# All down products token-major, shares applied behind them: a post-norm attention and expert block on eight cores

## The chip, the cores and the metric

The kernel runs on the eight cores of one Trainium2 chip, each on 512 of the 4096 tokens. No core waits for another. The time is that of the slowest core, in device microseconds (us). Per core there are TensorE (PE in the profile, its weight loads PEld), VectorE (DVE), ScalarE (ACT), GpSimd (POOL) and SyncE (SP), which issues most transfers.

## The reference

```python
x = _layernorm(x + attention(x, w_qkv, w_out))          # 16 heads of 8, sequence 1024
logits = einsum('bsh,eh->bse', x, router_w)             # 8 experts
weights, indices = top_k(softmax(logits), 2)
weights = weights / (weights.sum(-1) + 1e-06)
gate, up = split(einsum('bsh,ehi->bsei', x, w13), 2)    # inner width 256
y = einsum('bsei,eih->bseh', silu(gate) * up, w2)
out = _layernorm(x + (y_sel * weights).sum(axis=2))     # the two experts taken
```

All data are fp32. Every expert is computed for every token; a token's share is zero for the six experts that it did not take.

## The kernel before

A core's 512 tokens are two groups (`g`) of 256, each two tiles (`t`) of 128. Attention runs first, in 64 entries of a hand-written order. Its last two entries overlap the first expert's products.

The expert stage has 16 steps, `f = g * 8 + e`: all eight experts for group 0, then for group 1. In step `f` TensorE makes `gate(f)` and `up(f)` (six matmuls of 256 columns each, three passes over weights and tokens split in two parts) into one of three double banks, and then `down(f - 4)` (`DLAG = 4`). ScalarE makes `silu(f)`, VectorE multiplies by up (`up_times(f)`, L1030), and two steps later by the share of each token (`share_times(f - 2)`, L1039), which gives `hT[f]` with the inner width on partitions and tokens along the columns.

`down(f)` (L655) holds `w2` in the array and streams `hT`, so its result is feature-major, 128 features by 256 tokens. The eight products of a group add up in one half of the bank `psO`; the sum is opened by two identity matmuls that bring in x1 in two parts (L651, L652). fp32 matmuls show as two records each. The product of the last expert (`last_down`, L607) is token-major already: `hT` is the weight and `w2` streams; to it the sum of the other seven, turned by the identity (L610), is added. Group 0's sum is copied by ScalarE (`copy_y`) and turned by TensorE (`turn_y`, L597), and then normalised.

Since `hT` has tokens along the columns, a token's share must stand along the columns of every partition. For that the 16 rows of shares are turned (`turn_shares`, L591), copied out (L964, L793), stored to DRAM and read back with a broadcast over 128 partitions (`spread_shares` in SP's queue), once per group.

The shares of group 1 come from steps within the expert stage: `turn_x1(1)` and `route(1)` on TensorE, `rank_logits(1)` and `mark_taken(1)` on VectorE in step 5, the router's exponential on ScalarE behind `silu(6)` (with a table load before and after it), and `share(1)` on VectorE in step 6 (L981 to L990). All engines take their instructions in the order written.

Of the kernel before, what the change touches and what calls it, by code (L numbers as in the profile page):

```python
# [18 lines left out]
F32 = mybir.dt.float32  # L19
# [8 lines left out]
P = 128  # L28
# [45 lines left out]
FIRST_SHARES = 2  # L74
# [6 lines left out]
SLAG = 2  # L81
# [79 lines left out]
def post_ln_block(nc, head_rows, xT, xres, w_qkv, w_out, router_t, w13, w2, out):  # L161
    share_scratch = nc.dram_tensor("share_scratch", (GROUPS, NX * GT, P), F32).ap()

    with ExitStack() as ctx:
# [48 lines left out]
        x1_sb = sb("x1_sb", [P, GT, E])  # L213
# [10 lines left out]
        shares = sb("shares", [P, P // GT, GT])  # L224
        shares_sb = sb("shares_sb", [NX * GT, P])
        share_in = sb("share_in", [P, GROUPS, NX, G])
# [10 lines left out]
        yT_sb = sb("yT_sb", [P, G])  # L237
# [6 lines left out]
        psY = [psO[:, g * G:(g + 1) * G] for g in range(GROUPS)]  # L244
        y_turned_in = [[psM[:, t * P:(t + 1) * P] for t in range(GT)], [psB[(STEPS - 3 + t) % BUFFERS][:, 0:P] for t in range(GT)]]
# [26 lines left out]
        gates_ready, shares_turned = sem("gates_ready"), sem("shares_turned")  # L272
        shares_copied, shares_stored = sem("shares_copied"), sem("shares_stored")
        shares_in = [[sem(f"shares_in{g}_{piece}") for piece in range(2)] for g in range(GROUPS)]
        dve_step = sem("dve_step")

        gate_ready, up_ready, silu_done, up_used = sem("gate_ready"), sem("up_ready"), sem("silu_done"), sem("up_used")
        h_done = sem("h_done")
        y_ready, y_copied, y_turned = sem("y_ready"), sem("y_copied"), sem("y_turned")
# [43 lines left out]
        def _(sp):  # L323
# [23 lines left out]
            def spread_shares(g):  # L347

                sp.wait_ge(shares_copied, g + 1)
                sp.dma_start(share_scratch[g], shares_sb[:, :]).then_inc(shares_stored, 16)  # L350
                sp.wait_ge(shares_stored, (g + 1) * 16)
                for piece, (first, last) in enumerate(((0, FIRST_SHARES), (FIRST_SHARES, NX))):
                    row = share_scratch[g:g + 1, first * GT:last * GT, :].rearrange("o r p -> o (r p)")
                    sp.dma_start(share_in[:, g, first:last, :].rearrange("p e t -> p (e t)"),
                                 row.to_broadcast([P, (last - first) * G])).then_inc(shares_in[g][piece], 16)

# [27 lines left out]
            for g in range(GROUPS):  # L384
                spread_shares(g)
            for g in range(GROUPS):
# [6 lines left out]
        def _(pool):  # L393
# [10 lines left out]
            for e in range(NX):  # L404
                nc.gpsimd.memset(expert[:, e:e + 1], float(e))
            nc.gpsimd.memset(shares[:, :, :], 0.0).then_inc(constants_ready, 1)
# [33 lines left out]
        def _(pe):  # L440
# [134 lines left out]
            def turn_x1(g):  # L575
                take_misc(x1T_ready, g + 1)
                pe.wait_ge(x1_ready, g + 1)
                for t in range(GT):
                    last = nc.tensor.transpose(psM[:, t * P:(t + 1) * P], x1_sb[:, t, :], ident[:, :])
                last.then_inc(x1_turned, 1)  # L580
# [6 lines left out]

            def turn_shares(g):
                take_misc(shares_copied, g + 1)
                pe.wait_ge(gates_ready, g + 1)  # L590
                nc.tensor.transpose(psM[:, 0:P], shares[:, :, :].rearrange("p e t -> p (e t)"), ident[:, :]).then_inc(shares_turned, 1)  # L591

            def turn_y():
                take_misc(out_ready, 1)
                pe.wait_ge(y_copied, 1)
                for t in range(GT):
                    nc.tensor.transpose(y_turned_in[0][t], yT_sb[:, t * P:(t + 1) * P], ident[:, :]).then_inc(y_turned, 1)  # L597

            def last_down():

                f = STEPS - 1
                pe.wait_ge(h_done, f + 1)
                pe.wait_ge(up_used, f)
                pe.wait_ge(out_copied, PGS)
                for t in range(GT):
                    for blk in range(BLOCKS):
                        nc.tensor.matmul(y_turned_in[1][t], hT[:, f % HBUF, blk, t * P:(t + 1) * P], w2_sb[:, f % NX, blk, :], start=(blk == 0), stop=False)  # L607
                pe.wait_ge(y_copied, 2)
                for t in range(GT):
                    nc.tensor.matmul(y_turned_in[1][t], yT_sb[:, t * P:(t + 1) * P], ident[:, :], start=False, stop=True).then_inc(y_turned, 1)  # L610

# [28 lines left out]
            def up(f):  # L640

                need(pe, up_used, f - BUFFERS + 1)
                gate_or_up(f, 1).then_inc(up_ready, 1)

            def down(f):

                g, e = divmod(f, NX)
                y_bank = psY[g]
                if e == 0:
                    need(pe, y_copied, g)  # L650
                    nc.tensor.matmul(y_bank, ident_r[:, :], x1T_hi[:, g, :], start=True, stop=False)  # L651
                    nc.tensor.matmul(y_bank, ident_r[:, :], x1T_lo[:, g, :], start=False, stop=False)  # L652
                pe.wait_ge(h_done, f + 1)
                for blk in range(BLOCKS):
                    last = nc.tensor.matmul(y_bank, w2_sb[:, e, blk, :], hT[:, f % HBUF, blk, :], start=False,  # L655
                                            stop=(f in (NX - 1, STEPS - 2) and blk == BLOCKS - 1))
                last.then_inc(y_ready, 1)

            for n in range(-AHEAD, ENTRIES + LAG):
# [27 lines left out]
                if n == AT_SHARES:  # L687
                    turn_shares(0)
# [5 lines left out]
            for f in range(1, STEPS + DLAG - 1):  # L694
# [16 lines left out]
                if f == NX - 1:  # L711
                    turn_shares(1)
                if f == NX + 5:
                    turn_y()
            last_down()

        @block.scalar
        def _(act):
# [71 lines left out]
            def copy_shares(g):  # L790
                act.wait_ge(shares_turned, g + 1)
                need(act, shares_stored, g * 16)
                nc.scalar.copy(shares_sb[:, :], psM[0:NX * GT, 0:P]).then_inc(shares_copied, 1)  # L793

# [34 lines left out]
            def copy_y(g):  # L829
                act.wait_ge(y_ready, (g + 1) * NX - g)  # L830
                need(act, y_turned, g * GT)
                nc.scalar.copy(yT_sb[:, :], psY[g]).then_inc(y_copied, 1)

            for f in range(STEPS):
# [5 lines left out]
                if f == NX - 1:  # L840
                    copy_shares(1)
                if f == 6:
                    router_exps(1)
                if f == NX + 3:
                    copy_y(0)
            copy_y(1)

        @block.vector
        def _(dve):
# [86 lines left out]
            def norm1(g):  # L936
                need(dve, x1_turned, g)
                for t in range(GT):
                    n = g * GT + t
                    last = nc.vector.tensor_scalar(x1_sb[:, t, :], res_sb[:, t, :], moment[:, n, 0:1], var[:, 0, n:n + 1],  # L940
# [20 lines left out]

            def keep_shares():
                dve.wait_ge(shares_turned, 1)
                nc.vector.tensor_copy(shares_sb[:, :], psM[0:NX * GT, 0:P]).then_inc(shares_copied, 1)  # L964
# [12 lines left out]
            def share(g):  # L977
# [11 lines left out]
                need(dve, shares_turned, g)  # L989
                nc.vector.tensor_tensor(shares[:, 0:NX, :].rearrange("p e t -> p t e"), taken[:, :, 0, :], taken[:, :, 1, :],  # L990
                                        ALU.add).then_inc(gates_ready, 1)

            for n in range(-AHEAD, ENTRIES):
# [29 lines left out]
                if n == AT_SHARES:  # L1023
                    keep_shares()

            def up_times(f):
                dve.wait_ge(silu_done, f + 1)
                dve.wait_ge(up_ready, f + 1)
                silu = silu_sb[:, f % SILUS]
                nc.vector.tensor_tensor(silu, psB[f % BUFFERS][:, BANK:2 * BANK].rearrange("p (b t) -> p b t", b=BLOCKS), silu, ALU.mult).then_inc(up_used, 1)  # L1030

            def share_times(f):
# [5 lines left out]
                need(dve, y_ready, f - HBUF + 1)  # L1038
                nc.vector.tensor_tensor(hT[:, f % HBUF], silu_sb[:, f % SILUS], share_in[:, g, e, :].unsqueeze(1).to_broadcast([P, BLOCKS, G]),  # L1039
                                        ALU.mult).then_inc(h_done, 1)  # L1040

            def norm2(g):
                dve.wait_ge(y_turned, (g + 1) * GT)
                for t in range(GT):
                    n = (GROUPS + g) * GT + t
                    last = nc.vector.tensor_scalar(out_sb[:, g, t, :], y_turned_in[g][t], moment[:, n, 0:1], var[:, 0, n:n + 1],
# [3 lines left out]
            def statistics2(g):  # L1050
                for t in range(GT):
                    dve.wait_ge(y_turned, g * GT + (t + 1 if g else GT))
                    statistics(GROUPS + g, y_turned_in[g][t], t)
# [78 lines left out]
```

## Time and profile before

| what | value |
|---|---|
| median of 3 runs | 157.11 us (156.71 to 157.39) |
| the profiled execution | 156.82 us as a time, its span 155.0 us |
| spans of the eight cores | 154.3 to 155.0 us |
| TensorE, VectorE, ScalarE busy | 141.9, 119.9, 99.5 us |

The span is from the first to the last instruction on the slowest core. Times of instructions count from its start. A busy TensorE is not TensorE at its peak, since matmuls are pipelined and their ends are modelled: the distance between starts says what one costs in a stream.

### The profile page before, as it was taken

To read this page: it belongs to the slowest core of one execution; us is meant where nothing else is said; L and a number is where in the kernel's file an instruction comes from. 1 tells how busy PE (TensorE), PEld (TensorE's weight loads), DVE (VectorE), ACT (ScalarE), POOL (GpSimd) and SP (SyncE) were. 2 spreads that over 40 slices of the span, in tenths; PEclk is the share of its full clock that TensorE was granted. 3 is DMA by queue.
4 is the path that set the end of the run, shared out by engine and by line. 5 is a ranking of instruction groups with operands and counts; after the bars stand their busy time and mean duration, and the time that the engine had idled before them with its cause. 6 is when DMAs were issued, how large, how long until landed. Compare 5 with 4: busy or idle time off the path is not lost.

```text
span 155.0 us, 4277 instructions; the slowest of 8 cores (154.3 to 155.0 us)
## 1 busy us (share of the span) xinstructions
PE 141.9 (92%) x1776; PEld 98.2 (63%) x1776; DVE 119.9 (77%) x215; ACT 99.5 (64%) x149; POOL 25.7 (17%) x36
## 2 busy tenths in 40 slices
PE   0788979999999999999999999999999999999960
PEld 0332646555665655665655666576899999999850
DVE  4059989998989989989999999762079895466763
ACT  3345458898898898888888788878732672323100
POOL 8913600330330232030000001010001100001010
PEclk9999999999999999999999999999999999999996
DMA  4581357364164400000000000000640002700000
GB/s 101 117 171 34 87 133 154 97 165 104 32 160 106 102 7 0 5 1 5 0 5 1 4 3 5 0 5 2 82 193 0 6 0 30 243 4 0 0 34 34
DMA packets 6290, 8.64 MB, mean 56 GB/s; under 512 B 992, under 2 KB 3776, under 8 KB 6272
## 3 DMA queue, kind: packets, MB, share of 16 engines
q1 hardware_dynamic: 5888, 7.99, 20.9%
q10 hardware_dynamic: 384, 0.40, 1.1%
q8 instruction: 14, 0.23, 0.6%
q14 instruction: 4, 0.03, 0.1%
HBM read 6.30 MB, written 0.28 MB: 42 GB/s over the span
## 4 chain that ended last, share of the span: by engine, by line
PE 71%; issue 11%; ACT 8%; DMA 4%; DVE 3%; POOL 1%; POOLq 0%; DVEq 0%; ACTq 0%
PE psO L515 19%; PE wide L499 12%; PE wide L480 10%; ACT probs L759 5%; PE psO L655 5%; PE wide L614 5%; PE wide L616 4%; PE wide L615 4%; DMA w_qk_sb<-w_qkv 2%; PE psM L556 2%; DMA KX<-k_parts 2%; PE psM L550 1%; PE psO L445 1%; PE psM L445 1%; PE psO L455 1%
## 5 line engine op out<-in xcount | busy, mean ns | idle before, releaser
L867 DVE TENSOR_REDUCE maxima<-wide 128x2 f32<-128x1024 f32 x64 | 77.4, 1221 | 5.6 <-PE wide L480 4.4
L759 ACT ACTIVATE probs<-wide 128x1024 f32<-128x1024 f32 x64 | 65.3, 1022 | 11.3 <-PE wide L499 9.4
L515 PE MATMUL psO<-probs,VX 128*32 128x128 f32 x1024 | 41.2, 279 | 0.1
L480 PE MATMUL wide<-KX,QX 32*128 32x512 f32 x128 | 31.7, 493 | 2.8 <-DVE KX L857 1.1
L515 PEld LDWEIGHTS psO<-probs,VX 128*32 128x32 f32 x1024 | 24.1, 109 | 13.7 <-issue 11.1
L499 PE MATMUL wide<-QX,KX 32*128 32x256 f32 x256 | 32.1, 328 | 0.0
L499 PEld LDWEIGHTS wide<-QX,KX 32*128 32x128 f32 x256 | 18.9, 183 | 10.9 <-issue 8.9
L827 ACT ACTIVATE silu_sb<-wide 128x512 f32<-128x512 f32 x16 | 9.6, 598 | 17.2 <-PE wide L616 17.1
L614 PE MATMUL wide<-x1T_hi,w_hi 128*128 128x256 f32 x64 | 20.6, 322 | 0.0
L616 PE MATMUL wide<-x1T_hi,w_lo 128*128 128x256 f32 x64 | 18.1, 283 | 0.0
L615 PE MATMUL wide<-x1T_lo,w_hi 128*128 128x256 f32 x64 | 18.1, 283 | 0.0
L480 PEld LDWEIGHTS wide<-KX,QX 32*128 32x128 f32 x128 | 11.8, 181 | 10.0 <-ACT probs L759 3.0
L416 POOL TENSOR_TENSOR w_lo<-w_in,w_hi 128x512 fp32r<-128x512 f32 x8 | 10.2, 1274 | 39.8 <-ACT w_hi L753 39.8
L1030 DVE TENSOR_TENSOR silu_sb<-wide,silu_sb 128x512 f32<-128x512 f32 x16 | 10.9, 689 | 7.5 <-PE wide L616 7.5
L655 PE MATMUL psO<-hT,w_sb 128*128 128x256 f32 x60 | 14.9, 378 | 0.0
L422 POOL TENSOR_TENSOR var<-moment,minus_half 128x2 f32<-128x2 f32 x4 | 2.8, 695 | 67.0 <-DVE moment L915 67.0
L614 PEld LDWEIGHTS wide<-x1T_hi,w_hi 128*128 128x128 f32 x64 | 12.2, 190 | 0.9 <-issue 0.6
L615 PEld LDWEIGHTS wide<-x1T_lo,w_hi 128*128 128x128 f32 x64 | 12.2, 191 | 0.2
L616 PEld LDWEIGHTS wide<-x1T_hi,w_lo 128*128 128x128 f32 x64 | 12.2, 190 | 0.0
L655 PEld LDWEIGHTS psO<-hT,w_sb 128*128 128x128 f32 x60 | 10.4, 190 | 1.0
L1039 DVE TENSOR_TENSOR hT<-silu_sb,share_in 128x512 f32<-128x512 f32 x16 | 11.1, 705 | 0.0
L445 PE MATMUL psO<-xT_sb,w_rows_sb 128*128 128x512 f32 x2 | 2.1, 1142 | 4.8 <-ACT w_rows_sb L727 4.8
(118 smaller groups left out, 108.3 us busy)
## 6 DMA issues: line engine op xcount, KB each, us to landing
w_in<-w SPq DMA_DIRECT2D x8, 256.0 KB, 3.3
share_in<-share_scratch SPq DMA_DIRECT2D x2, 768.0 KB, 7.3
w_sb<-w SPq DMA_DIRECT2D x8, 128.0 KB, 4.4
KX<-k_parts SPq DMA_DIRECT2D x3, 256.0 KB, 4.5
xT_sb<-xT SPq DMA_DIRECT2D x2, 256.0 KB, 3.4
share_in<-share_scratch SPq DMA_DIRECT2D x2, 256.0 KB, 4.8
QX<-q_parts SPq DMA_DIRECT2D x3, 128.0 KB, 2.4
KX<-k_parts ACTq DMA_DIRECT2D x2, 128.0 KB, 2.6
```

What stands on the lines that cost most here:

```text
L416: nc.gpsimd.tensor_tensor(w13_lo[:, e, :], w13_in[:, e % WBUF, :], w13_hi[:, e, :].bitcast(F32), ALU.subtract).then_inc(w_split, 1)
L480: last = nc.tensor.matmul(target[:, head * BANK:(head + 1) * BANK], QX[rows, at, token:token + P], KX[rows, at, half * BANK:(half + 1) * B ...
L499: last = nc.tensor.matmul(target[:, head * BANK + k * G:head * BANK + (k + 1) * G], KX[rows, at, keys], QX[rows, at, g * G:(g + 1) * G], s ...
L515: last = nc.tensor.matmul(psO[at:at + VCOLS, pg % 2 * P:(pg % 2 + 1) * P], VX[:, j * KT + k, 2 * pair + head, :], probs[:, n % PBUF, head ...
L614: nc.tensor.matmul(target, high, high_t, start=True, stop=False)
L615: nc.tensor.matmul(target, high, low_t, start=False, stop=False)
L616: return nc.tensor.matmul(target, low, high_t, start=False, stop=True)
L655: last = nc.tensor.matmul(y_bank, w2_sb[:, e, blk, :], hT[:, f % HBUF, blk, :], start=False, stop=(f in (NX - 1, STEPS - 2) and blk == BLO ...
L759: nc.scalar.activation(probs[:, n % PBUF].rearrange("p h t -> p (h t)"), wide[buffer_of("scores", n)][:, :], ACT.Exp, scale=SCALE).then_in ...
L867: nc.vector.tensor_reduce(maxima[:, pg % 2, half, :, tile], wide[buffer_of("maxima", m)][:, :].rearrange("p (h k) -> p h k", h=2), AX_X, A ...
L1030: nc.vector.tensor_tensor(silu, psB[f % BUFFERS][:, BANK:2 * BANK].rearrange("p (b t) -> p b t", b=BLOCKS), silu, ALU.mult).then_inc(up_us ...
L1039: nc.vector.tensor_tensor(hT[:, f % HBUF], silu_sb[:, f % SILUS], share_in[:, g, e, :].unsqueeze(1).to_broadcast([P, BLOCKS, G]), ALU.mult ...
```

## The change

Every down product is made in the form of `last_down`: `hT` is the weight, `w2` streams, and the result is 128 tokens by 128 features for each tile. `hT` no longer holds the share; `up_times` writes it directly. For each step and tile VectorE then computes `y_sb = bank * share + y_sb` in one instruction (`add_expert`), with the share as a scalar per partition; for a group's first expert it adds to x1 in place of `y_sb`. It stands in the step's round behind `up_times(f)` and what else that round has: `add_expert(f - 4, t)`.

The products go to `psO`, from product 9 on to `psM` when `f` is odd; the second tile of product 15 goes to a double bank. TensorE waits, ahead of `down(f)`, for the adds of `f - 1` up to product 9, and of `f - 2` from there.

Removed are the turning, copying, storing and broadcasting of shares, the identity products of x1, the turning and copying of y, and `share_times`. The norm of group 0 moves from behind all steps to step 14, and both norms read `y_sb` in SBUF. GpSimd no longer clears the padded `shares` tile.

```diff
-        psY = [psO[:, g * G:(g + 1) * G] for g in range(GROUPS)]
+        def y_bank(f, t):
+            if f == STEPS - 1 and t == GT - 1:
+                return psB[(STEPS - 3) % BUFFERS][:, 0:P]
+            return (psM if f > NX and f % 2 == 1 else psO)[:, t * P:(t + 1) * P]
...
             def down(f):
-                g, e = divmod(f, NX)
-                y_bank = psY[g]
-                if e == 0:
-                    need(pe, y_copied, g)
-                    nc.tensor.matmul(y_bank, ident_r[:, :], x1T_hi[:, g, :], start=True, stop=False)
-                    nc.tensor.matmul(y_bank, ident_r[:, :], x1T_lo[:, g, :], start=False, stop=False)
+                e = f % NX
+                if f == 0:
+                    pe.wait_ge(out_copied, PGS)
                 pe.wait_ge(h_done, f + 1)
-                for blk in range(BLOCKS):
-                    last = nc.tensor.matmul(y_bank, w2_sb[:, e, blk, :], hT[:, f % HBUF, blk, :], start=False,
-                                            stop=(f in (NX - 1, STEPS - 2) and blk == BLOCKS - 1))
-                last.then_inc(y_ready, 1)
+                if f == NX + 1:
+                    pe.wait_ge(ranked_ready, GROUPS)
+                need(pe, y_added, (f if f <= NX + 1 else f - 1) * GT)
+                for t in range(GT):
+                    for blk in range(BLOCKS):
+                        last = nc.tensor.matmul(y_bank(f, t), hT[:, f % HBUF, blk, t * P:(t + 1) * P], w2_sb[:, e, blk, :],
+                                                start=(blk == 0), stop=(blk == BLOCKS - 1))
+                    last.then_inc(y_ready, 1)
...
+            def add_expert(f, t):
 
                 g, e = divmod(f, NX)
-                if e in (0, FIRST_SHARES):
-                    dve.wait_ge(shares_in[g][0 if e == 0 else 1], 16)
-                dve.wait_ge(up_used, f + 1)
...
+                dve.wait_ge(y_ready, f * GT + t + 1 if f == STEPS - 1 else (f + 1) * GT)
+                if e == 0:
+                    settle()
+                else:
+                    dve.wait_ge(y_added, (f - 1) * GT + t + 1)
+                former = x1_sb if e == 0 else y_sb
+                nc.vector.scalar_tensor_tensor(out=y_sb[:, g, t, :], in0=y_bank(f, t), scalar=shares[:, g, e, t:t + 1],
+                                               in1=former[:, g, t, :], op0=ALU.mult, op1=ALU.add).then_inc(y_added, 1)
...
             normalize(QUADS - 1)
-            for f in range(STEPS):
-                up_times(f)
+            for f in range(STEPS + DLAG):
+                if f < STEPS:
+                    up_times(f)
...
                 if f == 6:
                     share(1)
-                if f >= SLAG:
-                    share_times(f - SLAG)
+                if f >= DLAG:
+                    for t in range(GT):
+                        add_expert(f - DLAG, t)
                 if f == 5:
                     rank_logits(1)
                     mark_taken(1)
-                if f == NX + 5:
+                if f == NX + DLAG:
                     statistics2(0)
-            for f in range(STEPS - SLAG, STEPS):
-                share_times(f)
-
-            inverse_root(2)
-            norm2(0)
+                if f == NX + DLAG + 2:
+                    inverse_root(2)
+                    norm2(0)
+
             statistics2(1)
```

On VectorE, in step 6, the order before around the second group's shares is this (each row is line, operation, what it writes and reads, and what it waits for):

```order
L1030 TENSOR_TENSOR silu_sb<-wide,silu_sb 128x512 [waits up_ready,silu_done]
L981 TENSOR_TENSOR weight<-prob 128x2 [waits router_exp]
L982 TENSOR_REDUCE weight<-prob 128x2
L983 SCALAR_TENSOR_TENSOR weight<-weight 128x2 [waits dve_step]
L984 RECIPROCAL weight<-weight 128x2 [waits dve_step]
L985 TENSOR_TENSOR taken_weight<-prob,weight 128x4 [waits dve_step]
L987 TENSOR_TENSOR taken<-taken,taken_weight 128x16 [waits dve_step]
L987 TENSOR_TENSOR taken<-taken,taken_weight 128x16
L990 TENSOR_TENSOR shares<-taken 128x2x8 [waits shares_turned,dve_step]
L1039 TENSOR_TENSOR hT<-silu_sb,share_in 128x512 [waits up_used]
L1030 TENSOR_TENSOR silu_sb<-wide,silu_sb 128x512 [waits up_ready,silu_done]
```

And in the change, at the same place of VectorE, with the lines of the changed file:

```order
L958 TENSOR_TENSOR hT<-wide,silu_sb 128x512 [waits y_ready,up_ready,silu_done]
L913 TENSOR_TENSOR weight<-prob 128x2 [waits router_exp]
L914 TENSOR_REDUCE weight<-prob 128x2
L915 SCALAR_TENSOR_TENSOR weight<-weight 128x2 [waits dve_step]
L916 RECIPROCAL weight<-weight 128x2 [waits dve_step]
L917 TENSOR_TENSOR taken_weight<-prob,weight 128x4 [waits dve_step]
L919 TENSOR_TENSOR taken<-taken,taken_weight 128x16 [waits dve_step]
L919 TENSOR_TENSOR taken<-taken,taken_weight 128x16
L921 TENSOR_TENSOR shares<-taken 128x2x8 [waits dve_step]
L970 SCALAR_TENSOR_TENSOR y_sb<-psO,shares,y_sb 128x128 [waits y_added,y_ready] x2
L958 TENSOR_TENSOR hT<-wide,silu_sb 128x512 [waits y_ready,up_ready,silu_done]
```

The product with the share of expert 4 (L1039) is gone from behind `share(1)`; the two adds of expert 2 stand there.

On TensorE, in step 7, the down product of expert 3 stood so before, at the end of the step:

```order
L615 MATMUL wide<-x1T_lo,w_hi 128x256
L616 MATMUL wide<-x1T_hi,w_lo 128x256
L655 MATMUL psO<-hT,w_sb 128x256 [waits h_done]
L655 MATMUL psO<-hT,w_sb 128x256
L591 MATMUL psM<-ident,shares 128x128 [waits gates_ready,ranked_ready]
L614 MATMUL wide<-x1T_hi,w_hi 128x256 [waits silu_done,x1T_split]
L615 MATMUL wide<-x1T_lo,w_hi 128x256
```

And in the change, at the same place of TensorE:

```order
L573 MATMUL wide<-x1T_lo,w_hi 128x256
L574 MATMUL wide<-x1T_hi,w_lo 128x256
L614 MATMUL psO<-w_sb,hT 128x128 [waits y_added,h_done]
L614 MATMUL psO<-w_sb,hT 128x128 x3
L572 MATMUL wide<-x1T_hi,w_hi 128x256 [waits silu_done,x1T_split]
L573 MATMUL wide<-x1T_lo,w_hi 128x256
```

The transpose of shares is gone, the product is four matmuls of 128 columns in place of two of 256, and it waits for adds too.

## Rows read from the trace of the kernel before

**Rows 1.** The page's first line: the span and the cores.
```profile
span 155.0 us, 4277 instructions; the slowest of 8 cores (154.3 to 155.0 us)
```

**Rows 2.** By stretch: length, PE, PEld, DVE, ACT, POOL busy, clock, DMA.
```profile
118.00:144.00 26.00, 26.00 (x185) 24.72 (x184) 18.83 (x51) 10.24 (x18) 1.43 (x2) 1.00 0.16 42
```

**Rows 3.** Timeline, a regular round: start, duration, engine, line, operation, count.
```profile
130.62 1.03 PE L655 MATMUL psO<-hT,w_sb 128*128 128x256 f32 x4
131.60 0.28 PE L615 MATMUL wide<-x1T_lo,w_hi 128*128 128x256 f32 x1
132.92 1.03 PE L655 MATMUL psO<-hT,w_sb 128*128 128x256 f32 x4
130.89 0.69 DVE L1030 TENSOR_TENSOR silu_sb<-wide,silu_sb 128x512 f32<-128x512 f32 x1 [1.01 <-PE wide L616]
131.50 0.68 DVE L1039 TENSOR_TENSOR hT<-silu_sb,share_in 128x512 f32<-128x512 f32 x1
```

**Rows 4.** Timeline, the end of the stream and what follows it.
```profile
144.87 3.62 PE L655 MATMUL psO<-hT,w_sb 128*128 128x256 f32 x16
...
148.33 1.05 PE L607 MATMUL wide<-w_sb,hT 128*128 128x128 f32 x8
...
149.22 0.61 PE L610 MATMUL wide<-ident,yT_sb 128*128 128x128 f32 x4
149.64 0.52 DVE L903 BATCH_NORM_STATS2 stats<-wide 128x6 f32<-128x128 f32 x2 [0.78 <-PE wide L610]
150.20 0.25 DVE L909 BATCH_NORM_AGGREGATE moment<-stats 128x2 f32<-128x6 f32 x2
```

**Rows 5.** Timeline, TensorE: identity products, and behind the transposes.
```profile
118.11 0.28 PE L651 MATMUL psO<-x1T_hi,ident_r 128*128 128x256 f32 x1
...
118.35 1.02 PE L655 MATMUL psO<-hT,w_sb 128*128 128x256 f32 x4
...
127.00 0.28 PE L615 MATMUL wide<-x1T_lo,w_hi 128*128 128x256 f32 x1
...
140.05 1.03 PE L655 MATMUL psO<-hT,w_sb 128*128 128x256 f32 x4
...
141.26 0.28 PE L615 MATMUL wide<-x1T_lo,w_hi 128*128 128x256 f32 x1
```

**Rows 6.** Timeline around the second group's shares.
```profile
124.56 0.21 ACT L788 ACTIVATE prob<-prob 128x16 f32<-128x16 f32 x1
...
124.80 0.16 DVE L981 TENSOR_TENSOR weight<-prob 128x2 f32<-128x2 f32 x1
...
125.91 1.03 PE L655 MATMUL psO<-hT,w_sb 128*128 128x256 f32 x4
...
126.06 0.69 DVE L1039 TENSOR_TENSOR hT<-silu_sb,share_in 128x512 f32<-128x512 f32 x1
```

**Rows 7.** Timeline around the first transpose of shares, in attention.
```profile
105.84 0.14 PEld L591 LDWEIGHTS psM<-ident,shares 128*128 128x128 f32 x1 [0.20 <-issue]
...
106.30 0.26 ACT L770 COPY oT_sb<-psO 128x128 f32<-128x128 f32 x1
...
106.67 0.41 PEld L515 LDWEIGHTS psO<-probs,VX 128*32 128x32 f32 x16 [0.28 <-ACT probs L759]
```

**Rows 8.** Timeline, VectorE: norms from SBUF and from PSUM, inverse root.
```profile
118.44 0.60 DVE L940 TENSOR_SCALAR x_sb<-res_sb,moment,var 128x128 f32<-128x128 f32 x2
...
147.55 0.15 DVE L922 TENSOR_TENSOR var<-var 128x2 f32<-128x2 f32 x1
...
148.13 0.73 DVE L1046 TENSOR_SCALAR out_sb<-psM,moment,var 128x128 f32<-128x128 f32 x2
```

**Rows 9.** Timeline: a release from VectorE to TensorE, and a bare weight load.
```profile
11.85 0.68 DVE L857 TENSOR_TENSOR KX<-wide,lift 128x512 fp32r<-128x512 f32 x1
...
12.59 0.50 PE L480 MATMUL wide<-KX,QX 32*128 32x512 f32 x2 [0.63 <-DVE KX L857]
...
108.28 0.39 PE L614 MATMUL wide<-x1T_hi,w_hi 128*128 128x256 f32 x1
```

More of the change, by code:

```diff
@@ L73 @@
 NX, NI = 8, 256
-FIRST_SHARES = 2
 TAKEN = 2
@@ L80 @@
 SILUS = 4
-SLAG = 2
 NORMS = 2 * GROUPS * GT
@@ L223, in post_ln_block @@
         taken_weight = sb("taken_weight", [P, GT, TAKEN])
-        shares = sb("shares", [P, P // GT, GT])
-        shares_sb = sb("shares_sb", [NX * GT, P])
-        share_in = sb("share_in", [P, GROUPS, NX, G])
+        shares = sb("shares", [P, GROUPS, NX, GT])
+        y_sb = sb("y_sb", [P, GROUPS, GT, E])
         out_sb = sb("out_sb", [P, GROUPS, GT, E])
@@ L271, in post_ln_block @@
         logits_ready, shifted_ready, ranked_ready, router_exp = sem("logits_ready"), sem("shifted_ready"), sem("ranked_ready"), sem("router_exp")
-        gates_ready, shares_turned = sem("gates_ready"), sem("shares_turned")
-        shares_copied, shares_stored = sem("shares_copied"), sem("shares_stored")
-        shares_in = [[sem(f"shares_in{g}_{piece}") for piece in range(2)] for g in range(GROUPS)]
         dve_step = sem("dve_step")
-        gate_ready, up_ready, silu_done, up_used = sem("gate_ready"), sem("up_ready"), sem("silu_done"), sem("up_used")
+        gate_ready, up_ready, silu_done = sem("gate_ready"), sem("up_ready"), sem("silu_done")
         h_done = sem("h_done")
-        y_ready, y_copied, y_turned = sem("y_ready"), sem("y_copied"), sem("y_turned")
+        y_ready, y_added = sem("y_ready"), sem("y_added")
         out_ready, out_stored = sem("out_ready"), sem("out_stored")
@@ L345, in load_shift @@
                              shift_sb[:, :].bitcast(F32)).then_inc(shift_in, 16)
[L347 to L355, printed above, removed]
             sp.wait_ge(kx_cleared, 1)
@@ L384, in _ @@
             for g in range(GROUPS):
-                spread_shares(g)
-            for g in range(GROUPS):
                 sp.wait_ge(out_ready, g + 1)
@@ L404, in _ @@
             for e in range(NX):
-                nc.gpsimd.memset(expert[:, e:e + 1], float(e))
-            nc.gpsimd.memset(shares[:, :, :], 0.0).then_inc(constants_ready, 1)
+                last = nc.gpsimd.memset(expert[:, e:e + 1], float(e))
+            last.then_inc(constants_ready, 1)
             def low_part(i):
@@ L578, in turn_x1 @@
                 for t in range(GT):
-                    last = nc.tensor.transpose(psM[:, t * P:(t + 1) * P], x1_sb[:, t, :], ident[:, :])
+                    last = nc.tensor.transpose(psM[:, t * P:(t + 1) * P], x1_sb[:, g, t, :], ident[:, :])
                 last.then_inc(x1_turned, 1)
@@ L586, in route @@
                 last.then_inc(logits_ready, 1)
[L588 to L605, printed above, removed]
-                    for blk in range(BLOCKS):
[L607 to L610, printed above, removed]
             def three_passes(target, high, low, high_t, low_t):
@@ L640, in up @@
             def up(f):
[L642 removed]
+                need(pe, h_done, f - BUFFERS + 1)
                 gate_or_up(f, 1).then_inc(up_ready, 1)
             def down(f):
[L647 to L657 removed]
+                e = f % NX
+                if f == 0:
+                    pe.wait_ge(out_copied, PGS)
+                pe.wait_ge(h_done, f + 1)
+                if f == NX + 1:
[6 more added lines that the diff above has]
+                    last.then_inc(y_ready, 1)
             for n in range(-AHEAD, ENTRIES + LAG):
@@ L692, in _ @@
                     up(0)
-            for f in range(1, STEPS + DLAG - 1):
+            for f in range(1, STEPS + DLAG):
                 if f < STEPS:
@@ L788, in router_exps @@
                 nc.scalar.activation(prob[:, :, :], prob[:, :, :], ACT.Exp).then_inc(router_exp, 1)
[L790 to L793, printed above, removed]
             for i in range(len(FIRST)):
@@ L827, in silu @@
                 nc.scalar.activation(silu_sb[:, f % SILUS].rearrange("p b t -> p (b t)"), psB[f % BUFFERS][:, 0:BANK], ACT.Silu).then_inc(silu_done, 1)
[L829 to L832, printed above, removed]
             for f in range(STEPS):
@@ L936, in norm1 @@
             def norm1(g):
-                need(dve, x1_turned, g)
                 for t in range(GT):
                     n = g * GT + t
-                    last = nc.vector.tensor_scalar(x1_sb[:, t, :], res_sb[:, t, :], moment[:, n, 0:1], var[:, 0, n:n + 1],
+                    last = nc.vector.tensor_scalar(x1_sb[:, g, t, :], res_sb[:, t, :], moment[:, n, 0:1], var[:, 0, n:n + 1],
                                                    ALU.subtract, ALU.mult)
@@ L988, in share @@
                 link(last)
-                need(dve, shares_turned, g)
-                nc.vector.tensor_tensor(shares[:, 0:NX, :].rearrange("p e t -> p t e"), taken[:, :, 0, :], taken[:, :, 1, :],
-                                        ALU.add).then_inc(gates_ready, 1)
+                step(nc.vector.tensor_tensor(shares[:, g].rearrange("p e t -> p t e"), taken[:, :, 0, :], taken[:, :, 1, :], ALU.add))
             for n in range(-AHEAD, ENTRIES):
@@ L1051, in statistics2 @@
                 for t in range(GT):
-                    dve.wait_ge(y_turned, g * GT + (t + 1 if g else GT))
-                    statistics(GROUPS + g, y_turned_in[g][t], t)
+                    dve.wait_ge(y_added, ((g + 1) * NX - 1) * GT + t + 1)
+                    statistics(GROUPS + g, y_sb[:, g, t, :], t)
                 moments(GROUPS + g)
```

35 lines of the change are left out of this document (5 added, 30 removed).

## The prediction

> **What bounds the kernel now.** I read the spans first: 155.0 us on the profiled core, 156.82 us as a time, so 1.82 us lie outside the span [rows 1]. Then the busy time by stretch, for the expert stage, which begins near 108.3 us. Between 118 and 144 us TensorE is busy for all of the 26 us at a granted clock of 1.00 (its upper level, 2.4 GHz), while VectorE has 7.2 us free [rows 2]. So TensorE's own stream sets the time there, and work taken from VectorE, ScalarE or the DMA queues gives nothing by itself. The timeline of one regular round shows the same: down products start at 130.62 and at 132.92, a round of 2.30 us, and VectorE's two products (up times SiLU, then times share) start at 130.89 and 131.50, 0.61 apart, and then it idles [rows 3]. Behind the last matmul comes a chain in series: statistics, aggregate, root on GpSimd, norm, store [rows 4].
>
> **What TensorE loses.** (a) Each group began its sum with two identity products of x1: from 118.11 to 118.35, 0.24 us, twice, 0.48. (b) The transposes of shares and of y are priced by how much later the next round starts. After a down product the second gate matmul, L615, normally starts 0.98 after the product did (131.60 less 130.62). Behind the share transpose it came 1.09 after (127.00 less 125.91), so 0.11; behind the two y transposes 1.21 (141.26 less 140.05), so 0.23 [rows 3, 5, 6]. (c) The first share transpose, at 105.84, is hidden: the next PV product (L515) starts its weights at 106.67, and both what it needs, an exponential and the copy of psO that ScalarE makes from 106.30 to 106.56, come late without it [rows 7]. I take 0; the other bound is the 0.26 until the matmuls behind it. (d) The two fp32 products that turned yT at the end belong to the tail, below. Sum of (a) and (b): -0.82.
>
> **What TensorE gains.** A down product was 4 records of 256 columns; now it is 8 of 128. Both forms run in one stretch: 16 old records take from 144.87 to 148.33, 0.216 each, 0.865 a product; the 8 new-form records of expert 15 take from 148.33 to 149.22, 0.89 [rows 4]. So +0.025 a product. Eleven of them (experts 0 to 10) stand ahead of the tail: +0.27.
>
> **What VectorE does now.** One product of 512 (0.61 from start to start, row 131.50 less 130.89) stays, one goes. Two adds of 128 elements with a share from SBUF and an input from PSUM come. No row has this operation. Nearest below: two BN statistics of 128 from PSUM, 0.52 for both. Nearest above: two scalings of 128 with two per-partition scalars each, 0.60 from SBUF, 0.73 from PSUM [rows 4, 8]. With one scalar, but a second tensor from SBUF, I take 0.65 for the pair. The Trainium skill, "VectorE: DVE Perf Modes", section The DRAIN you can't avoid, says that a next operation does not start until the pipe is empty; here the first product of a round runs from 130.89 to 131.58 and the second starts at 131.50, 0.08 before that end [rows 3], so the row decides. By the rule the pair would be 0.08 dearer, and the sum with it.
>
> **Where TensorE must wait for them.** Up to product 9, product f waits for both adds of f-1 (all but the ninth write psO). In a regular round: product f-1 starts at 130.62 and ends at 131.51; VectorE, after its 512 product, is free at 131.50; results are seen about 0.17 after the slot (row 149.22: 0.61 for four records 0.11 apart), so the adds run from 131.68 to 132.33. The next product would start at 132.94. Slack 0.55, with 0.06 for the release. For expert 0 the group-1 norm is in front: it ends at 119.04, the 512 product brings 119.65, the adds 120.30, and product 1 comes no earlier than 118.35 + 2.30 = 120.65. It holds, by less.
>
> The exception is product 3. In the change's order the adds of expert 2 stand behind `share(1)`, the eight small operations that finish the second group's shares. These wait for ScalarE's router exponential, which ends at 124.77, behind a table load; `share(1)` starts at 124.80 and VectorE is free at 126.06 [rows 6]. Before, only products times share stood behind it, with a lead of rounds. Now product 3, at 125.91 before, waits for the adds: 126.06 + 0.65 = 126.71. A matmul starts 0.06 after VectorE's release (11.85 + 0.68 = 12.53, start 12.59), and after an idle its weight load is bare, 0.11 (0.39 against 0.28 for another of that shape) [rows 5, 9]. So 126.88, and the stall is 0.97. With a pair of 0.52 it is 0.84, with 0.73 it is 1.05. Both sides of this move earlier together, since the exponential hangs on TensorE's gate 6 through ScalarE. Nothing behind it on TensorE has slack, so it stays in the time. Behind it VectorE's product 7 and ScalarE's SiLU 7 follow in time; product 4 comes 1.43 (2.30 less 0.87) after product 3 ends and needs adds that end 0.8 after it.
>
> **The tail.** Take 144.87, where product 11 starts, as origin. Before: 4 products, the new-form one, the turned yT; the statistics start at 149.64 and the aggregate at 150.20 [rows 4]. After: five products of 0.89 end at 149.32; the last add starts 0.19 later (as the statistics stood to L610), 149.51; the first statistics follow 0.32 later, the second 0.24 after that but not before the add has written: 150.07; the aggregate 0.32 later, 150.39: +0.19. The last two scalings read SBUF, not PSUM: 0.60 against 0.73, -0.13 [rows 8]. Net +0.06. From product 10 on the banks alternate, so product f waits for the adds of f-2. But behind the adds of 10 VectorE now also has the inverse root (0.58, from 147.55 to 148.13) and the norm of group 0 (0.60 from SBUF) [rows 8], ahead of the last 512 product. Product 10, one round before the origin, starts at 142.57 and is seen at 143.63; its adds end at 144.28, root and norm at 145.46, the 512 product at 146.07, the adds of 11 at 146.72. Product 13 wants to start at 144.87 + 2 x 0.89 = 146.65. With 0.06 for the release that is a wait of 0.13, and up to 0.11 of bare weight load; I take +0.15, between 0 and 0.3. The same reckoning leaves product 15 at the edge.
>
> **Hidden.** The share copies, the DRAM round trip and the broadcast leave ScalarE, VectorE and SP's queue. VectorE never waited for the broadcast, and SP has only the output stores behind it, so I cost these at nothing. The store of group 0 leaves earlier, but the span ends with that of group 1.
>
> Sum: -0.82 + 0.27 + 0.97 + 0.06 + 0.15 = +0.63. Against the profiled time, 156.82, that is 157.45; the median shown, 157.11, is 0.29 above that execution, so 157.74. I predict 157.7.
>
> **Rivals.** *The wait at product 3 is absent or covered.* Then the sum is -0.34: 156.8. For it: TensorE's order at that place is otherwise the same and VectorE is idle much of this stage. Against it: the order of both engines and the end of `share(1)`, 0.15 after product 3 was due. With the tail's 0.15 gone too and the first share transpose worth its 0.26, 156.4, just short of faster by 0.5%. *Many waits of TensorE cost a slot each.* Each down product has one semaphore more to wait for. If each cost 0.2, as the idle before L591 in attention [rows 7], 16 x 0.2 = 3.2 on top: 160.9. Against it: that idle follows matmuls with 32-column weights, and the transpose behind product 3 has two waits and cost one slot of 0.11. It decides from 0.01 a product, as 0.16 us is missing to slower by 0.5%. *The adds are dearer than their bound* (the share operand or PSUM read costs more): the slack of 0.55 is used up only from a pair of 1.2, and from there every 0.1 costs 0.1 in each of eight rounds; already a pair of 0.85 brings 0.2 at product 3 and some 0.3 in the tail: 158.2. *The change does not do what it says* is no case: the program's order shows it.
>
> **Numbers.** Forecast, the wait as told: 0.60, 157.2 to 158.1. No wait or a covered one: 0.17, 156.2 to 157.2. Costs per wait: 0.08, 158.0 to 161. Dearer adds: 0.10, 157.9 to 158.8. Something in attention that moves: 0.05, either way. Half a per cent, 0.79 us, is what a measurement here can tell from no change: faster than 156.32, slower than 157.90. Of the forecast a fifth lies above 157.90. Faster is the lowest part of the second case and some of the last, 0.06 + 0.03 = 0.09; slower 0.60 x 0.2 + 0.08 + 0.10 + 0.01 = 0.31; same the rest, 0.60. The range for eight in ten is 156.5 to 158.5.
>
> **What would show it.** In the profile after: TensorE idle of some 0.9 us ahead of product 3, released by the add, and no other idle over 0.2 in the stage; 8 records of a product in 0.89 and rounds of 2.32; two adds in 0.52 to 0.73; last add, then statistics, and the aggregate about 1.07 after the last product's slot ends. I am wrong if product 3 follows its gate and up matmuls without a gap, if products carry small gaps, or if attention has another length up to 108.3 us.

## The result

The changed kernel takes 157.46 us (median of 20 executions, from 157.10), the kernel before 157.04 us in the same series. The ratio is 1.0035, with an interval of 1.0023 to 1.0047: some 0.55 us slower by the ratio, 0.42 by the medians, and inside the half per cent that was called no change. In some executions one or more cores take some per cent longer; the ratios leave these out, and E2's trace, in which core 5 was slow, is read on core 1.

The page of the changed kernel begins so; its profiled execution took 157.5 us:

```profile
span 155.7 us, 4404 instructions; the slowest of 8 cores (155.0 to 155.7 us)
PE 141.7 (91%) x1824; PEld 99.2 (64%) x1824; DVE 118.9 (76%) x230; ACT 98.5 (63%) x146; POOL 25.5 (16%) x35
```

The span is 0.7 longer than in [rows 1], TensorE 0.2 less busy. Attention has not moved: the first gate matmul stands at 108.28 as in [rows 9]. The same stretch as in [rows 2], and a part of it, by busy time (columns as there):

```profile
118.00:144.00 26.00, 25.28 (x219) 25.10 (x218) 17.11 (x57) 9.61 (x16) 1.43 (x2) 1.00 0.01 2
125.70:126.60 0.90, 0.19 (x2) 0.02 (x1) 0.81 (x5) 0.77 (x2) 0.00 (x0) 1.00 0.00 0
```

TensorE, busy all of it before, now lacks 0.72 us, and all of that lies between 125.7 and 126.6. The granted clock stays at 1.00. VectorE has 1.7 us less to do. The timeline of the changed kernel there (start, duration, engine, line, operation, count, idle before and its releaser), which answers to [rows 6]:

```profile
124.36 0.22 ACT L740 ACTIVATE prob<-prob 128x16 f32<-128x16 f32 x1
...
124.61 0.16 DVE L913 TENSOR_TENSOR weight<-prob 128x2 f32<-128x2 f32 x1
...
125.61 0.28 PE L574 MATMUL wide<-x1T_hi,w_lo 128*128 128x256 f32 x1
...
125.86 0.60 DVE L970 SCALAR_TENSOR_TENSOR y_sb<-psO,shares,y_sb 128x128 f32<-128x128 f32 x2
...
126.52 0.69 DVE L958 TENSOR_TENSOR hT<-wide,silu_sb 128x512 f32<-128x512 f32 x1
126.58 0.97 PEld L614 LDWEIGHTS psO<-w_sb,hT 128*128 128x128 f32 x8 [0.90 <-issue]
126.61 1.13 PE L614 MATMUL psO<-w_sb,hT 128*128 128x128 f32 x8 [0.72 <-DVE y_sb L970]
...
127.70 0.28 PE L573 MATMUL wide<-x1T_lo,w_hi 128*128 128x256 f32 x1
```

The last up matmul stands at 125.61, so product 3 was due 0.12 later, at 125.73. It starts at 126.61, released by the adds of expert 2 (L970), which start when `share(1)` is done. The second gate matmul, L573, stands 1.00 to 1.01 behind a product that waits for nothing (1.00 in the next fence, 1.01 for the products at 129.01 and 133.65); here, by 1.01, it should have come at 126.74 and comes at 127.70. The stall is 0.96 us.

A regular round, which answers to [rows 3]:

```profile
131.34 1.05 PE L614 MATMUL psO<-w_sb,hT 128*128 128x128 f32 x8
...
132.34 0.28 PE L573 MATMUL wide<-x1T_lo,w_hi 128*128 128x256 f32 x1
132.43 0.61 DVE L970 SCALAR_TENSOR_TENSOR y_sb<-psO,shares,y_sb 128x128 f32<-128x128 f32 x2
...
133.65 1.05 PE L614 MATMUL psO<-w_sb,hT 128*128 128x128 f32 x8
```

The adds take 0.61 and end at 133.04, 0.61 ahead of the next product. Rounds are 2.31 to 2.33 long. The waits of TensorE between 118 and 150 us name one only:

```profile
PE psO L614 <- DVE y_sb L970: 0.7, 1, 0.7
```

The tail, which answers to [rows 4]:

```profile
144.03 0.61 DVE L970 SCALAR_TENSOR_TENSOR y_sb<-psO,shares,y_sb 128x128 f32<-128x128 f32 x2
...
145.25 1.05 PE L614 MATMUL psM<-w_sb,hT 128*128 128x128 f32 x8
...
145.65 0.68 DVE L958 TENSOR_TENSOR hT<-wide,silu_sb 128x512 f32<-128x512 f32 x1
...
146.14 1.06 PE L614 MATMUL psO<-w_sb,hT 128*128 128x128 f32 x8
146.34 0.61 DVE L970 SCALAR_TENSOR_TENSOR y_sb<-psM,shares,y_sb 128x128 f32<-128x128 f32 x2
147.10 1.13 PE L614 MATMUL psM<-w_sb,hT 128*128 128x128 f32 x8
147.24 0.61 DVE L970 SCALAR_TENSOR_TENSOR y_sb<-psO,shares,y_sb 128x128 f32<-128x128 f32 x2 [0.28 <-PE psO L614]
148.07 1.06 PE L614 MATMUL psO<-w_sb,hT 128*128 128x128 f32 x8
148.27 0.61 DVE L970 SCALAR_TENSOR_TENSOR y_sb<-psM,shares,y_sb 128x128 f32<-128x128 f32 x2 [0.42 <-PE psM L614]
...
149.03 0.68 PE L614 MATMUL psM<-w_sb,hT 128*128 128x128 f32 x4
...
149.54 0.61 PE L614 MATMUL wide<-w_sb,hT 128*128 128x128 f32 x4
...
150.19 0.35 DVE L970 SCALAR_TENSOR_TENSOR y_sb<-wide,shares,y_sb 128x128 f32<-128x128 f32 x1
150.46 0.48 DVE L840 BATCH_NORM_STATS2 stats<-y_sb 128x6 f32<-128x128 f32 x2
150.97 0.25 DVE L846 BATCH_NORM_AGGREGATE moment<-stats 128x2 f32<-128x6 f32 x2
...
152.81 0.60 DVE L976 TENSOR_SCALAR out_sb<-y_sb,moment,var 128x128 f32<-128x128 f32 x2
```

Product 12 follows 11 after 0.89; 13, 14 and 15 follow after 0.96, 0.97 and 0.96. The list of waits does not show these: they are read from the starts. Products 13 and 15 start 0.15 after the adds of 11 and of 13 end (146.34 + 0.61 = 146.95, 148.27 + 0.61 = 148.88), so they wait for these. Product 14 waits for nothing: the adds of 12 end at 147.85, and 0.15 later, at 148.00, product 13 is still in the array, since its own first matmul was 0.08 longer (1.13 against 1.05). From the start of product 11 the aggregate comes after 5.72, before after 5.33 (150.20 less 144.87).

### The profile page after: what moved, and what is told of

The parts are those of the page before. It is cut to its first block, busy times and chain, and to the rows that moved or that the text cites. A ratio compares the mean times of both kernels' runs of the same rounds, so it can differ in the third digit from the quotient of the medians.

```text
span 155.7 us, 4404 instructions; the slowest of 8 cores (155.0 to 155.7 us)
## 1 busy us (share of the span) xinstructions
PE 141.7 (91%) x1824; PEld 99.2 (64%) x1824; DVE 118.9 (76%) x230; ACT 98.5 (63%) x146; POOL 25.5 (16%) x35
## 4 chain that ended last, share of the span: by engine, by line
PE 68%; issue 12%; ACT 7%; DVE 5%; DMA 4%; POOL 1%; POOLq 0%; DVEq 0%; ACTq 0%
PE psO L498 19%; PE wide L482 12%; PE wide L463 10%; ACT probs L711 5%; PE psO L614 5%; PE wide L572 4%; PE wide L573 4%; PE wide L574 4%; DMA w_qk_sb<-w_qkv 2%; PE psM L539 2%; DMA KX<-k_parts 2%; PE psM L533 1%; PE psO L428 1%; PE psM L428 1%; PE wide L428 1%
## 5 line engine op out<-in xcount | busy, mean ns | idle before, releaser
L572 PE MATMUL wide<-x1T_hi,w_hi 128*128 128x256 f32 x64 | 19.7, 308 | 0.0
L573 PE MATMUL wide<-x1T_lo,w_hi 128*128 128x256 f32 x64 | 18.1, 282 | 0.0
L958 DVE TENSOR_TENSOR hT<-wide,silu_sb 128x512 f32<-128x512 f32 x16 | 10.9, 689 | 6.6 <-ACT silu_sb L774 5.3
L614 PE MATMUL psO<-w_sb,hT 128*128 128x128 f32 x96 | 12.7, 275 | 0.7 <-DVE y_sb L970 0.7
L614 PEld LDWEIGHTS psO<-w_sb,hT 128*128 128x128 f32 x96 | 11.7, 191 | 0.9 <-issue 0.9
L573 PEld LDWEIGHTS wide<-x1T_lo,w_hi 128*128 128x128 f32 x64 | 12.2, 191 | 0.0
L970 DVE SCALAR_TENSOR_TENSOR y_sb<-psO,shares,y_sb 128x128 f32<-128x128 f32 x20 | 6.1, 346 | 2.0 <-PE psO L614 1.1
L833 DVE RECIPROCAL inv_sum<-psM 128x8 f32<-128x8 f32 x8 | 1.6, 199 | 7.0 <-PE psM L539 7.0
```

The source lines that it names most:

```text
L572: nc.tensor.matmul(target, high, high_t, start=True, stop=False)
L573: nc.tensor.matmul(target, high, low_t, start=False, stop=False)
L614: last = nc.tensor.matmul(y_bank(f, t), hT[:, f % HBUF, blk, t * P:(t + 1) * P], w2_sb[:, e, blk, :], start=(blk == 0), stop=(blk == BLOCK ...
L958: nc.vector.tensor_tensor(hT[:, f % HBUF], psB[f % BUFFERS][:, BANK:2 * BANK].rearrange("p (b t) -> p b t", b=BLOCKS), silu_sb[:, f % SILU ...
```

## The experiments

Each kernel was timed beside the kernel before on the same chip. A ratio to the changed kernel is worked out from the two ratios to the kernel before, and the time from that. If the two intervals are taken as independent, such a time is uncertain by some 0.3 us (E6 0.5, E8 0.7). So the effects of E2 and E3 are read from the distances in the traces, with which the times agree.

**E1, the adds ahead of `share(1)`.**

```diff
-                if f == 6:
-                    share(1)
                 if f >= DLAG:
                     for t in range(GT):
                         add_expert(f - DLAG, t)
+                if f == 6:
+                    share(1)
```

> The changed kernel with one exchange in step 6 of VectorE: the two adds of expert 2 stand ahead of share(1), not behind it. Theory (the wait at product 3 is share(1) standing ahead of the adds): product 3 follows its up matmuls without a gap, the stretch up to product 11 is shorter by 0.9 to 1.0 us, the time 156.4 to 156.6 against 157.46, ratio to the kernel before 0.996 to 0.998. share(1) starts some 0.6 later and nothing waits for it. Rival (the wait is the router's exponential and the table loads, which hold TensorE in another way, or it only moves to product 4): time within 0.3 of 157.46, with a gap at product 4 or 5.

Measured: 156.43 us, ratio 0.9978 (0.9961 to 0.9994). Against the changed kernel 0.9978 / 1.0035 = 0.9943, 0.9 us less. Its timeline at the same place:

```profile
124.51 0.60 DVE L970 SCALAR_TENSOR_TENSOR y_sb<-psO,shares,y_sb 128x128 f32<-128x128 f32 x2
...
125.03 0.15 DVE L913 TENSOR_TENSOR weight<-prob 128x2 f32<-128x2 f32 x1
...
125.56 0.28 PE L574 MATMUL wide<-x1T_hi,w_lo 128*128 128x256 f32 x1
...
125.67 1.05 PE L614 MATMUL psO<-w_sb,hT 128*128 128x128 f32 x8
...
128.00 1.05 PE L614 MATMUL psO<-w_sb,hT 128*128 128x128 f32 x8
```

Product 3 follows the up matmul by 0.11, and product 4 comes a plain round later, so the stall did not move on. `share(1)` starts 0.42 later than in the changed kernel (125.03 against 124.61) and nobody waits for it. The table loads are where they were. The wait was the place of `share(1)` ahead of the adds, and the rival falls.

**E2, root and norm of group 0 a step earlier.**

```diff
-                if f == NX + DLAG + 2:
+                if f == NX + DLAG + 1:
                     inverse_root(2)
                     norm2(0)
```

> The changed kernel with the inverse root and norm of group 0 one step earlier on VectorE (step 13, not 14). The prediction's theory for the tail (these operations hold up the adds of expert 11): the waits ahead of products 13, 14 and 15 go, 0.1 to 0.28 us less. Rival (the tail's waits come from two banks taking turns: add pair 0.61, result seen 0.2 after the slot and release 0.15 make 0.96, a slot 0.89): products 13, 14 and 15 still start 0.96 apart and the time is as before within 0.1.

Measured: 157.51 us, ratio 1.0033 (1.0017 to 1.0048), as the changed kernel. The tail's products on core 1:

```profile
144.85 1.05 PE L614 MATMUL psM<-w_sb,hT 128*128 128x128 f32 x8
...
145.74 1.06 PE L614 MATMUL psO<-w_sb,hT 128*128 128x128 f32 x8
...
145.94 0.61 DVE L970 SCALAR_TENSOR_TENSOR y_sb<-psM,shares,y_sb 128x128 f32<-128x128 f32 x2
...
146.69 1.13 PE L614 MATMUL psM<-w_sb,hT 128*128 128x128 f32 x8
...
147.66 1.06 PE L614 MATMUL psO<-w_sb,hT 128*128 128x128 f32 x8
```

Still 0.89, 0.95, 0.97. The norm is out of the way, and VectorE has been through its last 512 product before product 11 is seen. But the adds of expert 11 start 1.09 behind product 11 in both kernels (145.94 less 144.85, and 146.34 less 145.25). So the prediction's cause for the tail's wait is wrong.

**E3, a third bank in the tail.**

```diff
             if f == STEPS - 1 and t == GT - 1:
-                return psB[(STEPS - 3) % BUFFERS][:, 0:P]
+                return psB[(STEPS - 2) % BUFFERS][:, 0:P]
+            if f == STEPS - 3:
+                return psB[f % BUFFERS][:, t * P:(t + 1) * P]
+            if f > STEPS - 3:
+                return (psM if f % 2 == 0 else psO)[:, t * P:(t + 1) * P]
...
-                need(pe, y_added, (f if f <= NX + 1 else f - 1) * GT)
+                need(pe, y_added, (f if f <= NX + 1 else f - 1 if f < STEPS - 3 else f - 2) * GT)
```

> The changed kernel with a third bank in the tail: product 13 goes to a double bank that is free, so products 14 and 15 wait for the adds of three products before. Theory (alternation of two banks): products 12 to 15 start 0.89 apart and the tail, from the start of product 11 to the end of the last slot, is 4.45 and not 4.73; the time falls by 0.2 to 0.3 us. Rival (VectorE's load holds the products): the distances stay 0.96.

Measured: 157.23 us, ratio 1.0018 (1.0008 to 1.0029); against the changed kernel 0.9983, 0.27 us less. Its tail:

```profile
145.73 1.05 PE L618 MATMUL psM<-w_sb,hT 128*128 128x128 f32 x8
146.62 1.06 PE L618 MATMUL psO<-w_sb,hT 128*128 128x128 f32 x8
147.51 1.06 PE L618 MATMUL wide<-w_sb,hT 128*128 128x128 f32 x8
148.40 1.06 PE L618 MATMUL psM<-w_sb,hT 128*128 128x128 f32 x8
149.29 0.61 PE L618 MATMUL psO<-w_sb,hT 128*128 128x128 f32 x4
```

All 0.89 apart. The tail's waits were waits for a bank, of which there were two.

**E8, one bank.** The same mechanism at a larger dose.

```diff
-            return (psM if f > NX and f % 2 == 1 else psO)[:, t * P:(t + 1) * P]
+            return psO[:, t * P:(t + 1) * P]
...
-                need(pe, y_added, (f if f <= NX + 1 else f - 1) * GT)
+                need(pe, y_added, f * GT)
```

> The changed kernel with psO for every product (but the last tile), so each product waits for the adds of the one before. It doubles the dose of the tail's wait. Theory (cadence = slot + result seen + add pair + release, divided by the banks): in the tail products start 0.89 + 0.20 + 0.61 + 0.15 = 1.85 apart and not 0.96, four times, so the time is 3.4 to 3.6 us over the changed kernel, near 161.0; products 9 to 11, a full round apart, lose nothing. Rival (the 0.96 is the rate of VectorE or of the matmul form): far less than 3 us more.

Measured: 161.32 us, ratio 1.0267 (1.0222 to 1.0313), 3.6 us over the changed kernel by the ratios and 3.9 by the medians. Its tail:

```profile
145.43 1.05 PE L614 MATMUL psO<-w_sb,hT 128*128 128x128 f32 x8
146.51 0.61 DVE L970 SCALAR_TENSOR_TENSOR y_sb<-psO,shares,y_sb 128x128 f32<-128x128 f32 x2
147.27 1.13 PE L614 MATMUL psO<-w_sb,hT 128*128 128x128 f32 x8 [0.79 <-DVE y_sb L970]
148.44 0.61 DVE L970 SCALAR_TENSOR_TENSOR y_sb<-psO,shares,y_sb 128x128 f32<-128x128 f32 x2 [1.31 <-PE psO L614]
149.19 1.13 PE L614 MATMUL psO<-w_sb,hT 128*128 128x128 f32 x8 [0.80 <-DVE y_sb L970]
```

The distance is 1.92 from 147.27 to 149.19: product start to adds 1.17 (0.89 of slot, 0.08 of bare weight load, 0.20 until the result is seen), adds 0.61, release 0.14. I had left out the 0.08 and expected 1.85. Behind product 11, whose weight load was not bare, the distance is 1.84 (147.27 less 145.43). In the changed kernel the same chain runs from product 11 to 13, 1.85, and from 13 to 15, 1.93; two slots are 1.78, or 1.86 with the bare weight load of product 13, so each time TensorE waits 0.07. Three slots are 2.67, so with three banks the chain fits. Products 10 and 11, a full round apart, wait for nothing: product 11 stands at 145.43, 2.33 behind product 10 at 143.10.

**E4, E1 and E3 together.**

> Both: adds of expert 2 ahead of share(1), and three banks in the tail. If both waits are what they seem, the gains add: 1.2 to 1.25 us less than the changed kernel, 156.2 to 156.3, about 0.5% under the kernel before. If one is hidden behind the other, less than 1.0.

Measured: 156.26 us, ratio 0.9957 (0.9944 to 0.9970), 0.9922 against the changed kernel: 1.2 us less. The two gains add (0.9 and 0.3). This version is 0.4% faster than the kernel before, by an interval that does not touch 1, and the best of the study.

**E5, one wait more on each down product, in the kernel before.**

```diff
                 pe.wait_ge(h_done, f + 1)
+                pe.wait_ge(silu_done, f + 1)
                 for blk in range(BLOCKS):
```

> The kernel before, with one more semaphore wait on each down product in its step (silu_done of the same expert, long reached). My theory: a wait that is already met costs TensorE nothing, the time and the rounds of 2.30 stay, within 0.1 us. Rival of the prediction (each wait costs up to 0.2): rounds of up to 2.5 and 3 us more; 0.05 each would show as 0.75 us.

Measured: 156.95 us against 156.96, ratio 0.9995 (0.9986 to 1.0005). Its products:

```profile
130.62 1.03 PE L656 MATMUL psO<-hT,w_sb 128*128 128x256 f32 x4
132.91 1.03 PE L656 MATMUL psO<-hT,w_sb 128*128 128x256 f32 x4
```

The round is 2.29, before 2.30 [rows 3]. Fifteen waits that are already met cost nothing that shows, by the interval at most 0.08 us for all; that rival falls.

**E6, the broadcasts kept as transfers that nothing reads.**

```diff
+                sp.wait_ge(gate_ready, 1 + g * (NX + 2))
+                for first, last in ((0, 2), (2, NX)):
+                    row = xT[g:g + 1, 0:G].unsqueeze(1).to_broadcast([P, last - first, G])
+                    sp.dma_start(share_in[:, g, first:last, :], row).then_inc(extra_in, 16)
```

The definitions and the wait for them at SP's end are left out here.

> The changed kernel with the two broadcasts of 1 MB to 128 partitions put back as transfers that nothing reads, near their old times. Theory (the transfers lay beside the work): time within 0.1 us of the changed kernel. Rival (their traffic slowed the engines or the last store, so that taking them away gave something): 0.2 us or more over the changed kernel, with longer rounds while they run.

Measured: 157.40 us, ratio 1.0047 (1.0018 to 1.0076), an interval that holds the changed kernel's 1.0035. Written so, the transfers last longer than the old ones (a median of 17.1 us for 768 KB, before 7.3) but bring fewer bytes at a time. A stretch with the old ones, in the kernel before, and one with the new ones (the last two columns are the DMA share and GB/s), and the products in the latter:

```profile
132.00:136.00 4.00, 4.00 (x31) 3.81 (x29) 1.98 (x4) 1.19 (x2) 0.00 (x0) 1.00 0.71 229
```
```profile
136.00:140.00 4.00, 4.00 (x37) 4.00 (x36) 2.48 (x6) 0.77 (x2) 0.00 (x0) 1.00 0.96 72
```
```profile
136.10 1.05 PE L622 MATMUL psO<-w_sb,hT 128*128 128x128 f32 x8
138.42 1.05 PE L622 MATMUL psO<-w_sb,hT 128*128 128x128 f32 x8
```

In E6 the DMA engines are busy for 96% of the stretch, and the round is 2.32 all the same. In the kernel before, the round from 132.92 to 135.22 lies in the stretch of 229 GB/s and is 2.30, as the one ahead of it [rows 3]. The transfers cost the engines nothing that shows at either rate; by the times alone, up to some 0.7 us stays possible.

**E7, the identity products put back.**

```diff
+                if e == 0:
+                    nc.tensor.matmul(psO[:, G:2 * G], ident_r[:, :], x1T_hi[:, f // NX, :], start=True, stop=False)
+                    nc.tensor.matmul(psO[:, G:2 * G], ident_r[:, :], x1T_lo[:, f // NX, :], start=False, stop=True)
```

> The changed kernel with the two identity matmuls per group put back ahead of products 0 and 8, into a part of psO that nothing reads. Theory (TensorE's stream sets the time, 0.12 a matmul): 0.48 us more. For the two at product 8 nothing else changes; those at product 0 delay gate 6 and with it the exponential, so the wait at product 3 stays as it is. Rival (they lie in slack): less than 0.2.

Measured: 157.81 us, ratio 1.0061 (1.0048 to 1.0075), against the changed kernel 1.0026, 0.4 us more. The round with the second pair:

```profile
136.11 1.05 PE L617 MATMUL psO<-w_sb,hT 128*128 128x128 f32 x8
138.66 1.05 PE L617 MATMUL psO<-w_sb,hT 128*128 128x128 f32 x8
```

2.55 against 2.32, so 0.23 for the pair, 0.46 for both pairs. What TensorE's stream loses or gains in this stage is in the time.

## Why the prediction held, and where a step missed

The forecast was 157.7 us, +0.63 on the profiled span; the profiled execution shows +0.7 in the span, the median +0.4. The forecast had added 0.29, by which the median of three stood above the profiled execution; that of the changed kernel lies at its median (157.5 and 157.46). The sum by its terms:

| term | predicted | measured | from |
|---|---|---|---|
| identity products, transposes of shares and y | -0.82 | with the next, -0.58 up to product 11 | see below |
| eleven products in the new form | +0.27 | rounds 2.31 to 2.33, before 2.30 | regular rounds |
| stall at product 3 | +0.97 | +0.96, and E1 takes it away | both timelines |
| waits in the tail | +0.15 | +0.28 | tail, E3 |
| last add, statistics | +0.19 | +0.11 | tail |
| last norm from SBUF | -0.13 | -0.13 | 0.60 against 0.73 |
| sum | +0.63 | +0.64 | |

Product 11 starts 0.38 later than before (145.25 against 144.87); the first three terms gave +0.42. Taking off the stall of 0.96 leaves -0.58 for the first two, predicted -0.55. From product 11 to the aggregate it is 0.39 more, predicted 0.34. That the sums meet within 0.01 is in part luck: the tail's waits came out 0.13 larger than predicted, the last add with its statistics 0.08 smaller, the first two terms 0.03 lower and the stall 0.01 smaller.

**The stall** was right in place, releaser and size, but its parts erred against each other. `share(1)` was done 0.13 after product 3 was due, not 0.15 (125.86 less 125.73). The pair of adds took 0.60, not 0.65. The release took longer: from the adds' end at 126.46 the weight load needed 0.12 and the matmul 0.15 (126.61), where I had taken 0.06 from a row of attention; and the bare weight load cost 0.08, not 0.11.

**The tail's wait is the step that failed.** I said that the root and norm of group 0 would hold up the adds of expert 11, so that they start 1.20 after product 11 (146.07 less 144.87), with a wait at product 13 and product 15 at the edge. They started 1.09 after it, 0.20 after its slot of 0.89, and E2, which moved root and norm away, left them there. I had added whole durations for the adds and the norm in VectorE's queue (0.65 + 0.58 + 0.60 = 1.83 from the adds of 10 to the 512 product), where VectorE starts an operation some 0.08 before the recorded end of the one before (131.50 against 131.58 [rows 3]). It took 1.62 (144.03 to 145.65), and so the 512 product ended at 146.33, just when product 11 was seen, at 146.34. What held products 13 and 15 was the turn of a bank: slot 0.89, result seen 0.20, adds 0.61, release 0.15, in all 1.85, where two slots are 1.78. That is a wait of 0.07, twice, and each left the weight load bare for 0.08 or 0.07 more, in all some 0.28. E3 takes the waits away and E8 makes them longer. I had the parts for this on paper, but with a release too short by 0.09: 0.89 + 0.17 + 0.65 + 0.06 = 1.77, just under twice 0.89, which put product 15 at the edge. In the range named for it, 0 to 0.3, the value was near the top.

**What was costed at nothing.** The first share transpose, bounded by 0.26, was worth nothing: in both traces the PV product behind it loads its first weights at 106.67, and the first gate matmul stands at 108.28. The per-wait rival fell with E5. The broadcast costs the engines nothing to be seen (E6).

**The pair of adds** lay between its bounds, 0.61, the same as two scalings that read SBUF. For VectorE, the Trainium skill's page "VectorE: DVE Perf Modes", section Rules for kernel authors, advises to minimise the count of operations and not to look to fusing for speed. This case agrees on the count: one product of 512 elements went (0.68) and two adds of 128 came (0.61 for the pair), so with half the elements in all, in one operation more, VectorE saved 0.07 us in a round.

Why did a change that frees queues and VectorE not make the kernel faster? Its gain on TensorE, 0.58 us, was real; it was given back at two places, 0.96 and 0.28, both of them waits for a bank that VectorE must first read. E4, without the two, is faster than the kernel before by some 0.7 us. Before, the sum stayed in the bank, and TensorE waited for nothing but `hT`.

## What to carry to other kernels

When a sum moves from PSUM to VectorE, each product gets a new reader, and TensorE a new wait for it: look through VectorE's order for the one round in which something long and unrelated stands ahead of that reader, and put it behind. Work out how long it takes from a product's start to the next product in the same bank (slot, result seen, read, release), and compare that with as many slots as there are banks; add a bare weight load for each wait that is left; where products follow each other without other work between, as in a tail, two banks may not do where one does in the regular rounds.

## What the runs showed of the hardware

- An fp32 product as 8 records of 128 columns with a new weight each costs 0.89 against 0.865 as 4 of 256: the same columns in twice as many records cost 0.025 us more.
- `scalar_tensor_tensor` on 128 elements, with a scalar per partition, one input from PSUM and one from SBUF, takes 0.340 to 0.352 us (median 0.344 of the twenty that read `psO` and `y_sb`), two in a row 0.60 to 0.61. That is the time of two scalings from SBUF, 0.60, and less than that of two from PSUM, 0.73 [rows 8]. No run has the same add with both tensors in SBUF, so what its PSUM input costs is not shown.
- From the end of an add on VectorE to the weight load that waits for it there are 0.12 us, to its matmul 0.15, and the product's first matmul is 0.08 longer: 0.23 in all beside the add itself. From the end of a product's slot to the start of the add on it there are 0.20 us.
- Waits of 0.07 ahead of products do not appear in the list of waits; only the distances of starts show them.
